# The output product of a scan block: one product in plain fp32 in place of a three-round split product

## The chip, the cores and the metric

One NeuronCore of a Trainium2 chip (trn2) runs the whole kernel. The metric is the device time of one execution in microseconds (us), the median of several runs. Lower is better.

## What is computed

A small language-model tower over 8 sequences of 1024 tokens with 512 channels. Cut to what matters here:

```python
h = W_adapted[x]                                   # 8 x 1024 x 512
z = layernorm(h)
B_ssm, C_ssm, delta_bias = split(z @ Wx)           # 128, 128, 32 columns
gate = sigmoid(z @ Wg + bg)
delta = softplus(delta_bias[..., :, None] + B_ssm[..., None, :])
hst = exp(d_t * A) * hst + d_t * d_t               # scan over 1024 tokens, 32 heads x 128 states
y = einsum('blhn,bln->blh', hs, C_ssm)
y_full = (y per head + z * Dp) * gate
h = h + y_full @ Wo                                # Wo is 512 x 512: the product that changes
h = h + ffn(top 128 tokens of layernorm(h))        # routed by a logit per token
```

## The kernel before, in words

Each engine runs its own list of instructions, and semaphores order them. The list is a row of passes `one(b)`, b from -1 to 9. A pass handles three sequences at once, each in another phase: `pre` (gather, layer norm, products with Wx and Wg) of sequence b+1, `ssm` (the scan) of sequence b, `post` (gate, product with Wo, second layer norm, router logit) of sequence b-1, and `ffn` of sequence b-2. Pass -1 has only `pre`, pass 1 is the first with `post`, passes 2 to 6 hold all four, pass 7 has no `pre`, pass 8 has only `post` and `ffn`, and pass 9 only `ffn`. In the trace pass 1 runs from about 290 to 430 us, passes 2 to 6 take about 205 us each from there, pass 7 runs from about 1474 to 1640, and pass 8 to about 1766.

A pass is a loop over 32 steps h, one per head of the scan. In each step TensorE makes `ps_z` for the next head (`next_z`, L659), which waits until ScalarE has read the last `ps_z` (`Exp`, L526). ScalarE does four functions of 128x1024 per head (L526, L476, L535, L482). VectorE does one scan of 128x1024 (L937). Between these stand the pieces of the other phases, placed by the step number. The eight tiles of 128 tokens of `post` have `post_step(t)` = 6 + 3t:

- step 6+3t: TensorE transposes the gated tile into `ps_b` (L710), and ScalarE copies it to `yt_hi` in fp32r, the rounded type that TensorE takes in one instruction per product (L556).
- step 7+3t: VectorE makes the remainder `yt_lo` = `ps_b` - `yt_hi` (L989), ahead of the scan of that step. TensorE, after its `next_z`, waits for it and calls `split_product` (L641): for each of four blocks of channels three instructions, hi x hi, lo x hi and hi x lo, twelve in all, each 128x512, into `ps_b`.
- step 8+3t: VectorE adds `ps_b` to the residual `q_h` (L1030) and starts the second layer norm.

In passes 2 to 7 TensorE's piece of the `ffn` follows the Wo product in the same step: products with W1 (L775) or with W2 (L782), both in plain fp32. Halfway through these passes ScalarE loads the table of Gelu, runs it and loads its own table back (L618, L619).

In pass -1 VectorE splits Wo itself into `wo_hi` (L1051) and `wo_lo` (L1054), from a staging place in the tile `x`.

Of the kernel before, what the change touches and what calls it, by code (L numbers as in the profile page):

```python
# [4 lines left out]
F32 = mybir.dt.float32  # L5
F32R = mybir.dt.float32r
I32 = mybir.dt.int32
ALU = mybir.AluOpType
ACT = mybir.ActivationFunctionType
AX = mybir.AxisListType  # L10

P = 128
B, L, DM = 8, 1024, 512
# [5 lines left out]
KC = DM // P  # L19
TILES = L // P  # L20
# [36 lines left out]
def post_step(t):  # L57

    return 6 + 3 * t
# [3 lines left out]
WO_STEP = 6  # L63

# [7 lines left out]
def build(nc, ids, W, delta_t, train_row, train_col, Wx, Wg, bg, Wo, A_t, Dp, Wr, br, W1, b1_t, W2, b2, out):  # L72
# [7 lines left out]
    with ctx:  # L80
        def sb(name, shape, dt=F32):
            return ctx.enter_context(nc.sbuf_tensor(name, shape, dt))

        def sem(name):
            return ctx.enter_context(nc.semaphore(name))
# [20 lines left out]
        wo_hi, wo_lo = sb("wo_hi", [P, KC, DM], F32R), sb("wo_lo", [P, KC, DM], F32R)  # L106
# [10 lines left out]
        a = sb("decay", [N, ASLOTS, L])  # L117
        x = sb("states", [N, 2, GROUP, L])
# [11 lines left out]
        yt_hi, yt_lo = sb("yt_hi", [P, KC, P], F32R), sb("yt_lo", [P, KC, P], F32R)  # L130
# [26 lines left out]
        ps_b = ctx.enter_context(nc.psum_tensor("ps_b", [P, DM], F32))  # L157
# [5 lines left out]
        s_const, s_ids, s_stage, s_wload = sem("const_loaded"), sem("ids_loaded"), sem("table_built"), sem("weights_loaded")  # L163
        s_iota, s_zero, s_setup, s_split, s_wsplit = (
            sem("iota_done"), sem("zero_done"), sem("setup_done"), sem("split_done"), sem("wo_split"))
# [22 lines left out]
        s_ym, s_yf, s_qt, s_yth, s_ytl = sem("y_gated"), sem("y_full"), sem("post_t"), sem("yt_hi_ready"), sem("yt_lo_ready")  # L188
        s_wo, s_h1, s_st2, s_mv2, s_ln2, s_rs2 = sem("wo_done"), sem("h1_ready"), sem("stats2_ready"), sem("mv2_ready"), sem("lnv2_ready"), sem("rstd2_ready")
# [14 lines left out]
        def wait(eng, s, value):  # L204

            if not isinstance(value, int) or value > 0:
                eng.wait_ge(s, value)
# [41 lines left out]
        def _(sp):  # L249
# [18 lines left out]
            sp.dma_start(x[:, 1, 2:4, :].rearrange("p a (b n) -> p (a b) n", n=DM),  # L268
# [197 lines left out]
        def _(act):  # L466
# [28 lines left out]
            def one(b, pre=False, ssm=False, before=False, post=False, ffn=False, careful=False):  # L495

                for h in range(H):
# [45 lines left out]
                    if pre:  # L543
                        for t in range(TILES):
                            n = TILES * (b + 1) + t
# [4 lines left out]
                    if post:  # L550
                        for t in range(TILES):
                            n = TILES * (b - 1) + t
                            if h == post_step(t):
                                wait(act, s_qt, n + 1)
                                wait(act, s_wo, n)
                                act.activation(yt_hi[:, :, :].rearrange("p k n -> p (k n)"), ps_b[:, :], ACT.Copy).then_inc(s_yth, 1)  # L556
                    if pre:
                        for t in range(TILES):
                            n = TILES * (b + 1) + t
# [68 lines left out]
        def _(pe):  # L628
# [5 lines left out]
            pe.wait_ge(s_split, 1)  # L634

            def split_product(psum, lhs_hi, lhs_lo, rhs_hi, rhs_lo, more=False):

                parts = [(lhs_hi, rhs_hi), (lhs_lo, rhs_hi), (lhs_hi, rhs_lo)]
                for k in range(KC):
                    for j, (lhs, rhs) in enumerate(parts):  # L640
                        last = pe.matmul(psum, lhs[:, k, :], rhs[:, k, :], start=(k == 0 and j == 0),  # L641
                                         stop=(k == KC - 1 and j == 2 and not more))
                return last

            def one(b, pre=False, ssm=False, before=False, post=False, ffn=False):
# [34 lines left out]
                for h in range(H):  # L680
# [48 lines left out]
                    if post:  # L729
                        for t in range(TILES):  # L730
                            n = TILES * (b - 1) + t
                            if h == post_step(t) + 1:
                                if isinstance(b, int) and b == 1 and t == 0:
                                    wait(pe, s_wsplit, 2)
                                wait(pe, s_ytl, n + 1)
                                split_product(ps_b[:, :], yt_hi, yt_lo, wo_hi, wo_lo).then_inc(s_wo, 1)
# [52 lines left out]
        def _(dve):  # L789
# [47 lines left out]
            wo_st = x[:, 1, 2:4, :].rearrange("p a (b n) -> p (a b) n", n=DM)  # L837
# [117 lines left out]
            def one(b, pre=False, ssm=False, before=False, post=False, ffn=False, careful=False):  # L955
# [17 lines left out]
                for h in range(H):  # L973
# [10 lines left out]
                    if post:  # L984
                        for t in range(TILES):
                            n = TILES * (b - 1) + t
                            if h == post_step(t) + 1:
                                wait(dve, s_yth, n + 1)
                                dve.tensor_tensor(yt_lo[:, :, :].rearrange("p k n -> p (k n)"), ps_b[:, :],  # L989
                                                  yt_hi[:, :, :].rearrange("p k n -> p (k n)").bitcast(F32), ALU.subtract).then_inc(s_ytl, 1)  # L990
# [58 lines left out]
                    if isinstance(b, int) and b == -1 and h == WO_STEP:  # L1049

                        dve.tensor_copy(wo_hi[:, :, :], wo_st).then_inc(s_wsplit, 1)  # L1051
                    if isinstance(b, int) and b == -1 and h == WO_STEP + 4:
                        dve.wait_ge(s_wsplit, 1)
                        dve.tensor_tensor(wo_lo[:, :, :], wo_st, wo_hi[:, :, :].bitcast(F32), ALU.subtract).then_inc(s_wsplit, 1)  # L1054
# [60 lines left out]
```

## Time and profile before

| | |
|---|---|
| median of 3 runs | 1864.13 us (1863.75 to 1867.52) |
| the profiled execution, its own time | 1864.22 us |
| its span, first to last instruction | 1862.5 us |
| busy, share of the span | TensorE 74%, VectorE 77%, ScalarE 73%, GpSimd 33% |
| mean granted TensorE clock | 0.83 of full speed |
| the chain that ended last | TensorE 48%, ScalarE 17%, issue 17%, VectorE 14% |

PE is TensorE's matmul side, PEld its weight loads, DVE is VectorE, ACT is ScalarE, POOL is GpSimd and SP is SyncE. Times within the trace run from the start of the span. The duration that the profile gives for one matmul contains its run through the array, which overlaps the next one, so the pitch of a stream is read from the differences between starts. "Idle before" is how long the engine stood still ahead of an instruction, and the name behind the arrow is who released it.

### The profile page before, as it was taken

Reading aid. Unit: us, or ns where it says so; the run is one execution under the profiler, and the core shown is the slowest. Engines: PE = TensorE matmul, PEld = TensorE weight load, DVE = VectorE, ACT = ScalarE, POOL = GpSimd, SP = SyncE. Lnnn points to the kernel's source line nnn. Section 1 sums busy time; section 2 is a strip of 40 time slices with the busy share of each in tenths; the row PEclk is TensorE's granted clock in tenths of the full one; section 3 lists DMA queues with packets and bytes.
Section 4 is the critical chain, followed back from the end, with each engine's and each line's share of the span. In section 5 each row is a group of like instructions: output and inputs, shape, how many; then the busy total and the mean of one; then the engine's idle time right before and its main releaser. Section 6 shows DMA issues by size and latency. Waiting matters only on the chain.

```text
span 1862.5 us, 27950 instructions
## 1 busy us (share of the span) xinstructions
PE 1384.3 (74%) x9218; PEld 956.4 (51%) x9218; DVE 1441.0 (77%) x1950; ACT 1357.5 (73%) x1993; POOL 617.8 (33%) x451
## 2 busy tenths in 40 slices
PE   1858768884799759994899759984999658837645
PEld 0635536662676437662676347652775336416332
DVE  6347679998797888888997898888797879983340
ACT  0479999996698759986798859985798759921101
POOL 3423125533443334424444334424353023212300
PEclk9978858985799859995899769995899659958858
DMA  3322123423255424543265425443265215425624
GB/s 115 125 74 78 41 77 108 136 85 103 70 187 166 129 80 137 176 153 113 78 205 153 129 92 158 148 149 115 80 204 157 93 34 165 162 77 159 201 63 131
DMA packets 140699, 228.31 MB, mean 123 GB/s; under 512 B 18241, under 2 KB 51521, under 8 KB 140517
## 3 DMA queue, kind: packets, MB, share of 16 engines
q1 hardware_dynamic: 128436, 205.02, 33.9%
q0 software_dynamic: 12080, 21.15, 4.6%
q8 instruction: 79, 1.29, 0.3%
q14 instruction: 104, 0.84, 0.2%
HBM read 156.74 MB, written 86.11 MB: 130 GB/s over the span
## 4 chain that ended last, share of the span: by engine, by line
PE 48%; ACT 17%; issue 17%; DVE 14%; DMA 2%; POOL 1%; ACTq 0%; DVEq 0%; SPq 0%; POOLq 0%
PE ps_t L641 8%; PE ps_b L641 8%; PE ps_z L659 6%; PE ps_p L641 5%; PE ps_f L782 5%; PE ps_f L775 4%; ACT u L526 4%; PE ps_y L672 4%; ACT decay L482 4%; ACT u L535 4%; DVE states L937 3%; DVE one_hot L895 2%; PE ps_b L710 2%; DVE one_hot L892 2%; PE ps_x L691 1%
## 5 line engine op out<-in xcount | busy, mean ns | idle before, releaser
L937 DVE TENSOR_TENSOR_SCAN states<-decay,states 128x1024 f32<-128x1024 f32 x256 | 623.8, 2437 | 53.6 <-ACT decay L482 52.8
L659 PE MATMUL ps_z<-db_parts,head_sel 64*128 64x512 f32 x512 | 217.2, 509 | 152.7 <-ACT u L526 134.9
L526 ACT ACTIVATE u<-ps_z 128x1024 f32<-128x1024 f32 x256 | 261.5, 1021 | 94.0 <-PE ps_z L659 71.9
L482 ACT ACTIVATE decay<-u,a_t 128x1024 f32<-128x1024 f32 x256 | 293.3, 1146 | 0.0
L476 ACT ACTIVATE states<-u 128x1024 f32<-128x1024 f32 x256 | 270.3, 1056 | 0.0
L535 ACT ACTIVATE u<-u 128x1024 f32<-128x1024 f32 x256 | 270.1, 1055 | 0.3
L434 POOL TENSOR_TENSOR q_xd<-q_xd,y_now 128x512 f32<-128x512 f32 x64 | 88.2, 1377 | 427.6 <-DMA q_xd<-skip 426.1
L659 PEld LDWEIGHTS ps_z<-db_parts,head_sel 64*128 64x128 f32 x512 | 88.3, 215 | 250.7 <-ACT u L526 176.9
L672 PE MATMUL ps_y<-states,c_now 128*32 128x128 f32 x4096 | 166.4, 313 | 39.3 <-DVE picked L963 35.8
L419 POOL TENSOR_TENSOR xn<-xn,dp_row 128x512 f32<-128x512 f32 x64 | 100.8, 1575 | 247.5 <-PE ps_x L691 247.3
L672 PEld LDWEIGHTS ps_y<-states,c_now 128*32 128x32 f32 x4096 | 123.7, 124 | 94.1 <-issue 55.8
L442 POOL TENSOR_TENSOR q_h<-q_h,x 128x512 f32<-128x512 f32 x64 | 90.2, 1410 | 208.5 <-DVE x L1040 208.5
L782 PE MATMUL ps_f<-ffn_w,hid 128*128 128x512 f32 x256 | 130.1, 634 | 16.5 <-DMA ffn_w<-W 12.0
L775 PE MATMUL ps_f<-fxt,ffn_w 128*128 128x128 f32 x1024 | 130.7, 282 | 6.1 <-DMA ffn_w<-W 2.9
L775 PEld LDWEIGHTS ps_f<-fxt,ffn_w 128*128 128x128 f32 x1024 | 124.8, 196 | 15.1 <-issue 7.3
L438 POOL TENSOR_TENSOR q_gate<-q_gate,q_xd 128x512 f32<-128x512 f32 x64 | 115.4, 1802 | 13.9 <-DMA q_gate<-gates 5.6
L641 PE MATMUL ps_t<-wg_hi,xt_hi 128*128 128x512 f32 x256 | 116.0, 453 | 0.0
L989 DVE TENSOR_TENSOR yt_lo<-ps_b,yt_hi 128x512 fp32r<-128x512 f32 x64 | 44.1, 689 | 92.3 <-ACT yt_hi L556 92.3
L556 ACT ACTIVATE yt_hi<-ps_b 128x512 fp32r<-128x512 f32 x64 | 38.2, 597 | 104.9 <-PE ps_b L710 104.9
L378 POOL DMA_INDIRECT emb<-W,id_now x64 | 106.7, 1667 | 19.7 <-issue 13.9
L641 PE MATMUL ps_b<-wo_hi,yt_hi 128*128 128x512 f32 x256 | 111.7, 436 | 1.4 <-DVE yt_lo L989 1.4
L963 DVE TENSOR_TENSOR picked<-ps_y,diag 128x512 f32<-128x512 f32 x128 | 86.5, 676 | 30.8 <-issue 18.5
(168 smaller groups left out, 2898.6 us busy)
## 6 DMA issues: line engine op xcount, KB each, us to landing
ffn_w<-W SPq DMA_DIRECT2D x128, 512.0 KB, 4.2
embedded<-emb SPq DMA_DIRECT2D x64, 256.0 KB, 2.4
skip<-xn SPq DMA_DIRECT2D x64, 256.0 KB, 3.2
gates<-gate SPq DMA_DIRECT2D x64, 256.0 KB, 4.2
q_xd<-skip SPq DMA_DIRECT2D x64, 256.0 KB, 3.9
q_gate<-gates SPq DMA_DIRECT2D x64, 256.0 KB, 4.3
q_h<-embedded SPq DMA_DIRECT2D x64, 256.0 KB, 2.8
normed<-x SPq DMA_DIRECT2D x64, 256.0 KB, 4.2
```

What stands on the lines that cost most here:

```text
L378: pool.indirect_dma_start(emb[:, t % 4, :], None, W, bass.IndirectOffsetOnAxis(id_now[:, t:t + 1], 0)).then_inc(s_g1[p % 2], 16)
L438: pool.tensor_tensor(q_gate[:, t % 2, :], q_gate[:, t % 2, :], q_xd[:, 0, :], ALU.mult).then_inc(s_yf, 1)
L476: act.activation(x[:, h // GROUP % 2, h % GROUP, :], u[:, h % USLOTS, :], ACT.Square).then_inc(s_xa, 1)
L482: act.activation(a[:, h % ASLOTS, :], u[:, h % USLOTS, :], ACT.Exp, scale=a_t[:, h:h + 1]).then_inc(s_a, 1)
L526: act.activation(now, z, ACT.Exp).then_inc(s_zr, 1)
L535: act.activation(now, now, ACT.Ln, bias=1.0).then_inc(s_d, 1)
L641: last = pe.matmul(psum, lhs[:, k, :], rhs[:, k, :], start=(k == 0 and j == 0), stop=(k == KC - 1 and j == 2 and not more))
L659: pe.matmul(ps_z[:, half, :], head_sel[:, h:h + 1].broadcast_to([2 * H, P]), db_parts[:, DM * half:DM * half + DM], start=False, stop=True ...
L672: last = pe.matmul(ps_y[BLK * q:BLK * q + BLK, P * j:P * j + P], cc[:, BLK * k:BLK * k + BLK], x[:, g % 2, :, BLK * k:BLK * k + BLK], star ...
L775: last = pe.matmul(ps_f[:, col:col + P], w[:, k, P * f:P * f + P], fxt[:, k, :], start=(k == 0), stop=(k == KC - 1))
L782: last = pe.matmul(ps_f[:, :], hid[:, f, :], w[:, j, :], start=(f == 0), stop=(f == FT - 1))
L937: dve.tensor_tensor_scan(s, a[:, h % ASLOTS, :], s, 0.0, ALU.mult, ALU.add).then_inc(s_scan, 1)
```

## The change

`yt_hi`, `yt_lo`, `wo_hi` and `wo_lo` go. One fp32 tile `yt` and one fp32 tile `wo` take their place. ScalarE's copy out of `ps_b` is now to plain fp32. VectorE makes no remainder of `yt`, and it doesn't split Wo. TensorE waits for the copy alone and runs four products in plain fp32, each of which is issued as two instructions, eight in place of twelve. Wo is loaded straight into `wo`, and TensorE waits once for that load at the start.

```diff
--- before.py
+++ after.py
@@ -60,8 +60,6 @@
 
 FLAG_STEP = 29
 
-WO_STEP = 6
-
 FX_STEP = 7
 
 def chunk_step(c):
@@ -103,7 +101,7 @@
         eps_c, br_c = small[:, 0:1], small[:, 1:2]
         wx_hi, wx_lo = sb("wx_hi", [P, KC, PROJ], F32R), sb("wx_lo", [P, KC, PROJ], F32R)
         wg_hi, wg_lo = sb("wg_hi", [P, KC, DM], F32R), sb("wg_lo", [P, KC, DM], F32R)
-        wo_hi, wo_lo = sb("wo_hi", [P, KC, DM], F32R), sb("wo_lo", [P, KC, DM], F32R)
+        wo = sb("wo", [P, KC, DM])
         ffn_w = sb("ffn_w", [P, 2, 1024])
 
         id_f, id_i = sb("id_f", [P, B * TILES]), sb("id_i", [P, B * TILES], I32)
@@ -127,7 +125,7 @@
         stats, mv, rstd = sb("stats", [P, 4, 6]), sb("mv", [P, 4, 2]), sb("rstd", [P, 4])
 
         q_gate, q_xd, q_h = sb("q_gate", [P, 2, DM]), sb("q_xd", [P, 1, DM]), sb("q_h", [P, 2, DM])
-        yt_hi, yt_lo = sb("yt_hi", [P, KC, P], F32R), sb("yt_lo", [P, KC, P], F32R)
+        yt = sb("yt", [P, KC, P])
         x2 = sb("x2", [P, 2, DM])
         stats2, mv2, rstd2 = sb("stats2", [P, 2, 6]), sb("mv2", [P, 2, 2]), sb("rstd2", [P, 2])
 
@@ -161,8 +159,8 @@
                     nc.scalar.engine: sem("act_passed")}
 
         s_const, s_ids, s_stage, s_wload = sem("const_loaded"), sem("ids_loaded"), sem("table_built"), sem("weights_loaded")
-        s_iota, s_zero, s_setup, s_split, s_wsplit = (
-            sem("iota_done"), sem("zero_done"), sem("setup_done"), sem("split_done"), sem("wo_split"))
+        s_iota, s_zero, s_setup, s_split= (
+            sem("iota_done"), sem("zero_done"), sem("setup_done"), sem("split_done"))
         s_tm, s_ta = sem("table_mm"), sem("table_stored")
 
         s_seed, s_cc, s_dbh, s_dbl = sem("z_seeded"), sem("cc_ready"), sem("db_hi"), sem("db_lo")
@@ -185,7 +183,7 @@
 
         s_qh = [sem("post_h_even"), sem("post_h_odd")]
         s_ql, s_qx = [sem("post_load_even"), sem("post_load_odd")], sem("post_load_xg")
-        s_ym, s_yf, s_qt, s_yth, s_ytl = sem("y_gated"), sem("y_full"), sem("post_t"), sem("yt_hi_ready"), sem("yt_lo_ready")
+        s_ym, s_yf, s_qt, s_yt = sem("y_gated"), sem("y_full"), sem("post_t"), sem("yt_ready")
         s_wo, s_h1, s_st2, s_mv2, s_ln2, s_rs2 = sem("wo_done"), sem("h1_ready"), sem("stats2_ready"), sem("mv2_ready"), sem("lnv2_ready"), sem("rstd2_ready")
         s_x2, s_lg, s_base = sem("x2_ready"), sem("logit_ready"), sem("base_ready")
         s_store = [sem("store_even"), sem("store_odd")]
@@ -265,7 +263,7 @@
             sp.dma_start(wx_st[:, :, 2 * N + H:PROJ], wx_v[:, :, 2 * N:2 * N + H]).then_inc(s_wload, 16)
             sp.dma_start(x[:, 1, 0:2, :].rearrange("p a (b n) -> p (a b) n", n=DM),
                          Wg.rearrange("(k p) n -> p k n", p=P)).then_inc(s_wload, 16)
-            sp.dma_start(x[:, 1, 2:4, :].rearrange("p a (b n) -> p (a b) n", n=DM),
+            sp.dma_start(wo[:, :, :],
                          Wo.rearrange("(k p) n -> p k n", p=P)).then_inc(s_wload, 16)
 
             sp.wait_ge(s_stage, 1)
@@ -553,7 +551,7 @@
                             if h == post_step(t):
                                 wait(act, s_qt, n + 1)
                                 wait(act, s_wo, n)
-                                act.activation(yt_hi[:, :, :].rearrange("p k n -> p (k n)"), ps_b[:, :], ACT.Copy).then_inc(s_yth, 1)
+                                act.activation(yt[:, :, :].rearrange("p k n -> p (k n)"), ps_b[:, :], ACT.Copy).then_inc(s_yt, 1)
                     if pre:
                         for t in range(TILES):
                             n = TILES * (b + 1) + t
@@ -632,6 +630,7 @@
             pe.matmul(ps_b[0:TRAIN, :], one_hot[0:TRAIN, 0, 0:TRAIN], deltas, start=True, stop=True)\
               .then_inc(s_tm, 1)
             pe.wait_ge(s_split, 1)
+            pe.wait_ge(s_wload, 64)
 
             def split_product(psum, lhs_hi, lhs_lo, rhs_hi, rhs_lo, more=False):
 
@@ -730,10 +729,10 @@
                         for t in range(TILES):
                             n = TILES * (b - 1) + t
                             if h == post_step(t) + 1:
-                                if isinstance(b, int) and b == 1 and t == 0:
-                                    wait(pe, s_wsplit, 2)
-                                wait(pe, s_ytl, n + 1)
-                                split_product(ps_b[:, :], yt_hi, yt_lo, wo_hi, wo_lo).then_inc(s_wo, 1)
+                                wait(pe, s_yt, n + 1)
+                                for k in range(KC):
+                                    last = pe.matmul(ps_b[:, :], yt[:, k, :], wo[:, k, :], start=(k == 0), stop=(k == KC - 1))
+                                last.then_inc(s_wo, 1)
                     if ffn:
                         if h < 2:
 
@@ -834,7 +833,6 @@
             dve.wait_ge(s_const, 144)
             wx_st = ffn_w[:, :, :].rearrange("p a b -> p (a b)")[:, 0:KC * PROJ].rearrange("p (k n) -> p k n", k=KC)
             wg_st = x[:, 1, 0:2, :].rearrange("p a (b n) -> p (a b) n", n=DM)
-            wo_st = x[:, 1, 2:4, :].rearrange("p a (b n) -> p (a b) n", n=DM)
             dve.tensor_copy(wx_hi[:, :, :], wx_st)
             link(dve.tensor_copy(wg_hi[:, :, :], wg_st))
             dve.tensor_tensor(wx_lo[:, :, :], wx_st, wx_hi[:, :, :].bitcast(F32), ALU.subtract)
@@ -981,13 +979,6 @@
                                 wait(dve, s_xth, n + 1)
                                 dve.tensor_tensor(xt_lo[:, :, :].rearrange("p k n -> p (k n)"), ps_x[:, :],
                                                   xt_hi[:, :, :].rearrange("p k n -> p (k n)").bitcast(F32), ALU.subtract).then_inc(s_xtl, 1)
-                    if post:
-                        for t in range(TILES):
-                            n = TILES * (b - 1) + t
-                            if h == post_step(t) + 1:
-                                wait(dve, s_yth, n + 1)
-                                dve.tensor_tensor(yt_lo[:, :, :].rearrange("p k n -> p (k n)"), ps_b[:, :],
-                                                  yt_hi[:, :, :].rearrange("p k n -> p (k n)").bitcast(F32), ALU.subtract).then_inc(s_ytl, 1)
                     if h >= 2 and ssm:
                         scan(b, h - 2)
                     if careful:
@@ -1046,12 +1037,6 @@
                                 dve.tensor_tensor_reduce(out=one_hot[:, 0:4, :].rearrange("p t c -> p (t c)"), in0=x2[:, q, :], in1=wr_row[:, :], scale=1.0,
                                                          scalar=br_c, op0=ALU.mult, op1=ALU.add,
                                                          accum_out=logit[:, t:t + 1]).then_inc(s_lg, 1)
-                    if isinstance(b, int) and b == -1 and h == WO_STEP:
-
-                        dve.tensor_copy(wo_hi[:, :, :], wo_st).then_inc(s_wsplit, 1)
-                    if isinstance(b, int) and b == -1 and h == WO_STEP + 4:
-                        dve.wait_ge(s_wsplit, 1)
-                        dve.tensor_tensor(wo_lo[:, :, :], wo_st, wo_hi[:, :, :].bitcast(F32), ALU.subtract).then_inc(s_wsplit, 1)
                     if pre and h == FLAG_STEP:
 
                         wait(dve, s_pe, TILES * (b + 2))
```

## Rows read from the trace of the kernel before

**Rows 1.** The page, part 1: busy us (share of the span) and instructions, by engine.

```profile
PE 1384.3 (74%) x9218; PEld 956.4 (51%) x9218; DVE 1441.0 (77%) x1950; ACT 1357.5 (73%) x1993; POOL 617.8 (33%) x451
```

**Rows 2.** The page, part 4: shares of the chain that ended last, by line.

```profile
PE ps_t L641 8%; PE ps_b L641 8%; PE ps_z L659 6%; PE ps_p L641 5%; PE ps_f L782 5%; PE ps_f L775 4%; ACT u L526 4%; PE ps_y L672 4%; ACT decay L482 4%; ACT u L535 4%; DVE states L937 3%; DVE one_hot L895 2%; PE ps_b L710 2%; DVE one_hot L892 2%; PE ps_x L691 1%
```

**Rows 3.** Busy time by stretch; columns in its first row.

```profile
core 0: us, PE busy (x) PEld busy (x) DVE busy (x) ACT busy (x) POOL busy (x), PEclk, DMA share, GB/s
290.00:436.00 146.00, 120.48 (x857) 83.54 (x845) 143.68 (x154) 134.34 (x200) 65.76 (x41) 0.90 0.35 118
905.00:1035.00 130.00, 123.81 (x892) 89.85 (x891) 111.97 (x125) 120.67 (x192) 53.60 (x34) 0.97 0.53 165
1474.00:1640.00 166.00, 116.55 (x886) 76.63 (x886) 144.08 (x187) 139.84 (x174) 38.46 (x28) 0.79 0.31 102
1640.00:1770.00 130.00, 78.69 (x380) 55.35 (x380) 65.30 (x141) 19.75 (x48) 35.22 (x31) 0.78 0.49 157
```

**Rows 4.** Waits in 905 to 1035: total us, times, longest.

```profile
PE ps_z L659 <- ACT u L526: 6.2, 2, 4.6
...
DVE yt_lo L989 <- ACT yt_hi L556: 9.7, 6, 3.2
```

**Rows 5.** TensorE in order of time: start, us, engine, line, what [idle before].

```profile
998.37 0.50 PE L641 MATMUL ps_b<-wo_hi,yt_hi 128*128 128x512 f32 x1
998.71 0.39 PE L641 MATMUL ps_b<-wo_hi,yt_lo 128*128 128x512 f32 x1
...
1001.21 0.59 PE L782 MATMUL ps_f<-ffn_w,hid 128*128 128x512 f32 x1
...
1001.21 1.88 PE L782 MATMUL ps_f<-ffn_w,hid 128*128 128x512 f32 x4
1003.02 0.72 PE L659 MATMUL ps_z<-db_parts,head_sel 64*128 64x512 f32 x2
```

**Rows 6.** ScalarE and TensorE in order of time, first half of a pass.

```profile
912.99 0.60 ACT L615 ACTIVATE fxt<-ps_f 128x512 f32<-128x512 f32 x1 [1.35 <-PE ps_f L761]
...
914.55 0.73 PE L659 MATMUL ps_z<-db_parts,head_sel 64*128 64x512 f32 x2 [1.60 <-ACT u L526]
...
979.35 1.15 ACT L583 ACTIVATE hid<-ps_f,b1s 128x128 f32<-128x128 f32 x4 [0.40 <-PE ps_f L775]
...
986.53 1.22 PE L659 MATMUL ps_z<-db_parts,head_sel 64*128 64x512 f32 x2 [4.59 <-ACT u L526]
```

**Rows 7.** ScalarE and VectorE in order of time, second half of that pass.

```profile
1003.78 1.02 ACT L526 ACTIVATE u<-ps_z 128x1024 f32<-128x1024 f32 x1 [0.89 <-PE ps_z L659]
...
1022.59 1.03 ACT L526 ACTIVATE u<-ps_z 128x1024 f32<-128x1024 f32 x1 [1.16 <-PE ps_z L659]
...
1037.80 0.69 DVE L1030 TENSOR_TENSOR q_h<-q_h,ps_b 128x512 f32<-128x512 f32 x1 [0.58 <-PE ps_b L641]
...
1040.17 1.02 ACT L526 ACTIVATE u<-ps_z 128x1024 f32<-128x1024 f32 x1 [1.06 <-PE ps_z L659]
```

**Rows 8.** VectorE's groups: busy us, mean ns, idle before and its releaser.

```profile
L989 DVE TENSOR_TENSOR yt_lo<-ps_b,yt_hi 128x512 fp32r<-128x512 f32 x64 | 44.1, 689 | 92.3 <-ACT yt_hi L556 92.3
...
L1051 DVE CAST wo_hi<-states 128x2048 fp32r<-128x2048 f32 x1 | 1.2, 1221 | 0.0
```

**Rows 9.** TensorE and ScalarE in order of time, the pass from 290.

```profile
350.06 0.41 PE L641 MATMUL ps_p<-wx_hi,xt_hi 128*128 128x320 f32 x1 [1.97 <-DVE xt_lo L982]
...
355.90 0.60 ACT L556 ACTIVATE yt_hi<-ps_b 128x512 fp32r<-128x512 f32 x1 [3.10 <-PE ps_b L710]
```

**Rows 10.** ScalarE in order of time, the pass from 1474.

```profile
1604.68 1.02 ACT L526 ACTIVATE u<-ps_z 128x1024 f32<-128x1024 f32 x1 [0.78 <-PE ps_z L659]
```

**Rows 11.** The chain in order of time, the pass from 1640: start, us, what.

```profile
1679.88 0.70 DVE yt_lo L989
...
1680.63 5.43 PE ps_b L641 x12
...
1728.94 3.41 PE ps_f L782 x4
```

## The prediction, made before the changed kernel was run

> **What bounds the kernel now.** I read the busy shares first [rows 1]: VectorE 77%, TensorE 74%, and ScalarE 73%. None of them is the bound by its share, and the change touches two: it takes work from the busiest and gives some to the second. So I took the chain that ended last [rows 2]. TensorE's lines lead it, and the Wo product itself (`ps_b` L641) has 8% of 1862.5 us, about 149 us. One product in its usual clock lasts 2.84 us (below), so some 50 of the 64 lie on the chain. The remainder `yt_lo` is not among its lines at all.
>
> Then the passes one by one [rows 3]. In the middle of pass 4 (905 to 1035 us) TensorE is busy 123.8 of 130 us, ScalarE 120.7 and VectorE only 112.0. In pass 1 (290 to 436) it is VectorE: 143.7 of 146. In pass 7 (1474 to 1640) no engine is full, and in pass 8 (from 1640) all are loose, and transfers set the pace.
>
> In the middle of pass 4 TensorE stands still for one thing only, the read of `ps_z` by ScalarE, 6.2 us in two waits [rows 4]. These two are at 914.55 (1.60) and at 986.53 (4.59, where ScalarE has the Gelu and its two table loads) [rows 6]. Between and behind them it never rests. Who is late at the joints? ScalarE waited for TensorE's transposes of the routed tokens (1.35) ahead of the first wait and for its W1 products (0.40) just ahead of the Gelu [rows 6]. After each Wo product behind the Gelu it waited for `ps_z` (0.89, 1.16, 1.06), and VectorE waited 0.58 us for the last tile's product [rows 7]. So even where TensorE waits for ScalarE, ScalarE is late because TensorE was. A longer Wo product goes to the end of the pass whole.
>
> **The change part by part.**
>
> *The product, the new price.* Before: the twelve start at 998.37 and the next operation starts at 1001.21, 2.84 us [rows 5]. Plain fp32 with the same shape is in the trace as the W2 product. Four instructions there last 1.88 us and one 0.59, so the pitch is (1.88 - 0.59)/3 = 0.43 us, and from the first start to the next operation it is 1.81 us, of which the last instruction has 1.81 - 3 x 0.43 = 0.52 [rows 5]. Eight take 7 x 0.43 + 0.52 = 3.53 us. The growth is 3.53 - 2.84 = **0.69 us** a tile. The ends: 8 x 0.43 = 3.44 gives 0.60, and 2 x 1.81 = 3.62 gives 0.78. Weight loads are in both numbers, since each instruction of both streams has one.
>
> The row says that a plain product costs 0.86 us against 0.227 us, (1001.21 - 998.71)/11, for one rounded instruction: nearly four of them. The Trainium skill ("FP8 and Floating Point Precision", TensorE Precision Notes) says that true fp32 takes four passes through the array, high and low halves each with each. By that rule the change exchanges three passes for four, and with 0.227 us a pass the growth would be 4 x 0.227 = 0.91 us a tile, against the 0.69 of the rows. The trace agrees with the four passes (0.86 against 4 x 0.227 = 0.91) and not quite with the time of one.
>
> *Passes 2 to 6*, eight tiles each, all of them on TensorE's unbroken stretch: 40 x 0.69 = **+27.6** (24.0 to 31.2).
>
> *VectorE's remainder.* It goes: 0.689 us each, 44.1 in all, and 92.3 us of idle time ahead of it, in which the scan of the step was queued behind it for ScalarE's `yt_hi` [rows 8]. In passes 2 to 6 that makes VectorE readier for work it isn't late with: nobody in rows 6 and 7 waits for it. TensorE's own wait for `yt_lo` is gone too, but between the copy and the product it has `ps_t` and others to do. Priced at 0. What is late next there is TensorE still.
>
> *Pass 1.* Here VectorE is full and doesn't wait; TensorE waited 1.97 us for VectorE's `xt_lo`, and for that reason ScalarE then waited 3.10 for TensorE [rows 9]. Eight remainders less are 8 x 0.69 = -5.5 at the most. ScalarE is busy 134.3 of 146 [rows 3] and soon takes over, and TensorE, 120.5 of 146, has room for its 5.5. I take **-4** (-5.5 to +1, the latter if the longer products meet the low clock there).
>
> *Pass 7.* After some of the products ScalarE waits for `ps_z` (0.78 at 1604.68) [rows 10], and at others it has heads in hand. I count four of eight tiles: 4 x 0.69, **+3** (0 to +6).
>
> *Pass 8.* The first tile is on the chain: 0.70 of `yt_lo` goes, and its twelve instructions took 5.43 us, in the low clock. Four plain ones took 3.41 in that clock, so eight take 6.82, +1.4 [rows 11]. With a tile or two more on the chain at 0.7 to 1.4 each: **+2** (0 to +5). Elsewhere the loads and stores between the tiles hide it.
>
> *The split of Wo.* The cast is one instruction of 1.22 us with `wo_lo` behind it, in pass -1, where VectorE has idle time [rows 8]. Nothing. The load goes to another place in the same order, and TensorE's new wait for it comes when VectorE's splitting, which waits for the same load, is done. Nothing. ScalarE's copy keeps its size.
>
> The sum: +27.6 - 4 + 3 + 2 = +28.6. On the profiled execution's 1864.2 us (span 1862.5), which is also the median of the runs within 0.1 us, that is **1893 us**. Its own range: 24.0 - 5.5 = +18.5 to 31.2 + 1 + 6 + 5 = +43, so 1883 to 1907.
>
> **The rivals.**
>
> *The Gelu's hold absorbs it.* TensorE stands 4.59 us ahead of 986.53. If it isn't late at the joint before, the growth of the four tiles between 914.55 and there vanishes: 5 x 4 x 0.69 = 13.8, and the time would be 1879. For it: that wait is in every full pass. Against: the 0.40 us for which ScalarE waited for TensorE right ahead of the Gelu [rows 6]. It decides if ScalarE's work there slips for another reason by over 0.40 + 2.8 us.
>
> *VectorE is the bound (faster).* If the scans, not TensorE, set the steps, each tile gives back 0.69: 64 x 0.69 = 44, so 1820; with pass 1's kind alone in passes 2 to 6 it would be less. For it: the highest share [rows 1], and 9.7 us of waits of `yt_lo` for ScalarE in the 130 us [rows 4], which put scans back. Against: VectorE is busy 112.0 of 130 there, TensorE 123.8 [rows 3]. It decides from the point where eight instructions take under 2.84 us, that is a pitch of 0.355, or where TensorE finds 0.69 us of rest in each tile.
>
> *The clock.* In the low clock (1.2 of 2.4 GHz) eight take 6.82 us, 3.3 more than 3.53. The stretch behind the Gelu's hold starts low, as 914.55 against 986.53 shows: the same two `ps_z` instructions, 0.73 against 1.22 us [rows 6]. If the first product behind it in each of five passes also fell into that, it would be 5 x 3.3 = 16 more: 1909. Against: the granted clock is 0.97 in 905 to 1035 [rows 3], and the change makes TensorE busier, not idler.
>
> **How the numbers follow.** The forecast 0.76, the Gelu's hold 0.11, the clock 0.06, faster 0.05, no change 0.02. A measurement of this kernel can tell about 0.2% (3.7 us) from no change. Faster 0.05, within it 0.03 (a hold and a help of VectorE together), slower 0.92. The range of 1880 to 1905 takes in most of the forecast's own and the edge of the hold's.
>
> **What would show it.** Eight instructions a tile, 3.5 us from the first to the next operation; TensorE's busy time up by some 40 us and VectorE's down by 44 to 47; passes 2 to 6 longer by 5.5 us each, pass 1 shorter by about 4; ScalarE's waits for `ps_z` longer, 1.6 to 1.9 us where they were 0.9 to 1.2; VectorE's scans starting earlier, waiting for ScalarE's decay. If the full passes grow by 2 to 3 us only, the Gelu's hold took the first half. If they shrink, VectorE was the bound. What would make it wrong is above all the assumption that a delay of TensorE reaches the end of the pass whole in all five.

## The result, and the profile after

The changed kernel takes 1891.22 us (median of 4 runs, 1888.32 to 1894.14) against 1863.94 us before, a ratio of 1.0143 with a 95% interval of 1.0122 to 1.0164. The forecast was 1893, range 1880 to 1905. The profiled execution took 1894.14 us, its span 1892.4, which is 29.9 us over the span of before.

The page after, part 1 and the lines of part 4, as [rows 1, 2] of before:

```profile
PE 1426.0 (75%) x8962; PEld 906.9 (48%) x8962; DVE 1392.5 (74%) x1884; ACT 1359.5 (72%) x1993; POOL 610.5 (32%) x451
...
PE ps_b L734 10%; PE ps_t L640 9%; PE ps_z L658 6%; PE ps_p L640 5%; PE ps_f L774 5%; PE ps_f L781 5%; PE ps_y L671 4%; ACT u L524 4%; ACT decay L480 3%; ACT u L533 3%; DVE states L935 3%; PE ps_b L709 2%; DVE one_hot L893 2%; DVE one_hot L890 2%; PE ps_f L754 1%
```

TensorE is busy for 41.7 us more, in 256 instructions less. VectorE is busy for 48.5 us less, and spends what it gained in waiting: in passes 3 to 6 its scans waited three times for ScalarE's decay, 6.2 us in all, and wait 31 times now, 56.3 us in all. The product has 10% of the chain where it had 8%.

The product in pass 4 and what it does to the neighbours, after, in order of time (TensorE, ScalarE ahead of the Gelu, TensorE behind it, ScalarE, VectorE), as [rows 5, 6, 7]:

```profile
1026.62 3.70 PE L734 MATMUL ps_b<-wo,yt 128*128 128x512 f32 x8
1030.15 1.88 PE L781 MATMUL ps_f<-ffn_w,hid 128*128 128x512 f32 x4
...
989.35 1.14 ACT L581 ACTIVATE hid<-ps_f,b1s 128x128 f32<-128x128 f32 x4 [1.32 <-PE ps_f L774]
...
996.52 1.22 PE L658 MATMUL ps_z<-db_parts,head_sel 64*128 64x512 f32 x2 [4.59 <-ACT u L524]
...
1014.23 1.02 ACT L524 ACTIVATE u<-ps_z 128x1024 f32<-128x1024 f32 x1 [1.59 <-PE ps_z L658]
...
1033.74 1.02 ACT L524 ACTIVATE u<-ps_z 128x1024 f32<-128x1024 f32 x1 [1.86 <-PE ps_z L658]
...
1052.01 1.02 ACT L524 ACTIVATE u<-ps_z 128x1024 f32<-128x1024 f32 x1 [1.75 <-PE ps_z L658]
...
1049.64 0.69 DVE L1021 TENSOR_TENSOR q_h<-q_h,ps_b 128x512 f32<-128x512 f32 x1 [1.89 <-PE ps_b L734]
```

From the start of the product to the next operation it is 1030.15 - 1026.62 = 3.53 us. ScalarE's three waits for `ps_z` were 0.89, 1.16 and 1.06 and are 0.70, 0.70 and 0.69 longer. Ahead of the Gelu ScalarE waits 1.32 us where it waited 0.40, and the wait of TensorE behind the Gelu is 4.59 us as before. VectorE waited 0.58 us for the last tile's product before and waits 1.89 us now.

A stretch of 130 us of pass 4, after, from its first product on; the second stretch in [rows 3] begins 2 us ahead of that product:

```profile
913.50:1043.50 130.00, 123.81 (x822) 82.11 (x819) 102.62 (x112) 116.75 (x182) 51.79 (x33) 0.97 0.52 163
```

TensorE is busy for 123.81 us in both, and ScalarE's and VectorE's times are lower: the engine that was full stays full.

How long is each pass? VectorE's product of `ident` with the logits stands once in each, at its end. Two of these rows before, and two after:

```profile
431.21 1.23 DVE L950 TENSOR_TENSOR one_hot<-ident,logit 128x1024 f32<-128x1024 f32 x1
642.15 1.23 DVE L950 TENSOR_TENSOR one_hot<-ident,logit 128x1024 f32<-128x1024 f32 x1
```

```profile
427.13 1.23 DVE L948 TENSOR_TENSOR one_hot<-ident,logit 128x1024 f32<-128x1024 f32 x1
640.91 1.23 DVE L948 TENSOR_TENSOR one_hot<-ident,logit 128x1024 f32<-128x1024 f32 x1
```

With these rows and the starts of the first and the fifth product a pass falls into three pieces. Times in us, sums over the passes 2 to 6:

| profiled execution | pass 1 ends | start to first product | first to fifth | fifth to end | pass 7 | pass 8 |
|---|---|---|---|---|---|---|
| before | 431.2 | 297.4 (56.2 to 63.2) | 338.2 (67.6 each) | 401.9 | 175.2 | 123.5 |
| changed | 427.1 | 301.4 (58.3 to 62.1) | 354.9 (70.4 or 71.9) | 413.7 | 176.5 | 123.2 |
| changed, second execution | 427.3 | 300.7 (57.0 to 62.2) | 356.5 (70.4 or 71.9) | 411.0 | 175.4 | 122.4 |

Each line is one profiled execution. The differences of the first two lines are -4.1, +4.0, +16.7, +11.8, +1.3 and -0.3, and 0.4 us lie behind pass 8: together 29.9, but for the rounding.

### The profile page after: what moved, and what is told of

It reads as the page before. It is cut to its first block, busy times and chain, and to the rows that moved or that the text cites. A ratio compares the mean times of both kernels' runs of the same rounds, so it can differ in the third digit from the quotient of the medians.

```text
span 1892.4 us, 27371 instructions
## 1 busy us (share of the span) xinstructions
PE 1426.0 (75%) x8962; PEld 906.9 (48%) x8962; DVE 1392.5 (74%) x1884; ACT 1359.5 (72%) x1993; POOL 610.5 (32%) x451
## 4 chain that ended last, share of the span: by engine, by line
PE 53%; ACT 16%; issue 15%; DVE 12%; DMA 2%; POOL 0%; ACTq 0%; DVEq 0%; SPq 0%; POOLq 0%
PE ps_b L734 10%; PE ps_t L640 9%; PE ps_z L658 6%; PE ps_p L640 5%; PE ps_f L774 5%; PE ps_f L781 5%; PE ps_y L671 4%; ACT u L524 4%; ACT decay L480 3%; ACT u L533 3%; DVE states L935 3%; PE ps_b L709 2%; DVE one_hot L893 2%; DVE one_hot L890 2%; PE ps_f L754 1%
## 5 line engine op out<-in xcount | busy, mean ns | idle before, releaser
L734 PE MATMUL ps_b<-wo,yt 128*128 128x512 f32 x512 | 240.7, 613 | 0.7 <-ACT yt L554 0.7
L417 POOL TENSOR_TENSOR xn<-xn,dp_row 128x512 f32<-128x512 f32 x64 | 95.8, 1497 | 259.3 <-PE ps_x L690 259.0
L734 PEld LDWEIGHTS ps_b<-wo,yt 128*128 128x128 f32 x512 | 94.2, 193 | 115.5 <-issue 114.4
L384 POOL DMA_INDIRECT emb<-adapted,row_now x64 | 81.6, 1275 | 104.8 <-DMA emb<-W,id_now 90.9
L980 DVE TENSOR_TENSOR xt_lo<-ps_x,xt_hi 128x512 fp32r<-128x512 f32 x64 | 44.1, 690 | 96.8 <-ACT xt_hi L547 96.8
```

The costliest lines, as they stand in the source:

```text
L734: last = pe.matmul(ps_b[:, :], yt[:, k, :], wo[:, k, :], start=(k == 0), stop=(k == KC - 1))
```

## The experiments

All ratios are to the kernel before, run beside the version on the same chip, with 95% intervals. A single version scatters by up to 1% (1854.25 to 1872.04 us in 23 runs of the kernel before on one chip). The piece from the first to the fifth product repeats to 0.1 us or falls into two lengths, and so says more than a total. All pieces are from one profiled execution of each version, two of the changed kernel.

**TensorE's part alone.**

```diff
+                                wait(dve, s_yt, n + 1)
+                                dve.tensor_tensor(rest[...], ps_b[:, :], yt[...], ALU.subtract).then_inc(s_rest, 1)
-                                wait(pe, s_yt, n + 1)
+                                wait(pe, s_rest, n + 1)
```

> TensorE's part alone: the plain product as in the changed kernel, with VectorE's remainder kept as an operation that nobody uses, and TensorE waiting for it as before. Theory (TensorE's growth of 0.69 us a tile reaches the end of the full passes whole, VectorE's relief is worth about 4 us and in pass 1 only): 4 us above the changed kernel, 1.016 to 1.018 of the kernel before, pass 1 as long as before or a little longer, passes 2 to 7 as in the changed kernel. Rival (VectorE's relief is worth something in every pass and hid part of the growth): 10 us or more above the changed kernel, over 1.021.

Measured: 1902.05 us, 1.0223 (1.0185 to 1.026). That is over the expected ratio, and taken alone it would speak for the rival. The pieces don't: pass 1 ends at 430.2, and the pieces of the full passes sum to 303.7, 354.9 and 414.1, where the changed kernel has 301.4, 354.9 and 413.7, and 300.7, 356.5 and 411.0 in its second execution. Pass 7 has 177.6 us and pass 8 125.1. So the remainder costs 3 us in pass 1, at most what the starts scatter by in the full passes, and 1 to 3 us each in passes 7 and 8, together 6 to 8 us and not 4. The two ratios, 1.0223 and the changed kernel's 1.0151 (below), are 13 us apart. What the pieces don't hold of that isn't explained; it is no more than the intervals allow.

**VectorE's part alone.**

```diff
-                                wait(pe, s_ytl, n + 1)
-                                split_product(ps_b[:, :], yt_hi, yt_lo, wo_hi, wo_lo).then_inc(s_wo, 1)
+                                wait(pe, s_yth, n + 1)
+                                split_product(ps_b[:, :], yt_hi, yt_hi, wo_hi, wo_lo).then_inc(s_wo, 1)
```

and VectorE's operation at L989 taken out.

> VectorE's part alone: three rounds of rounded products as before, twelve instructions, but no remainder: the rounded copy stands in its place in the second round, so the low part of y is left out. Theory: pass 1 is 4 us shorter, the full passes keep their length, 0.9975 to 0.999 of the kernel before. Rival (VectorE sets the steps in the full passes too): 0.69 us for each of 64 tiles, 1820 us, 0.976.

Measured: 1859.38 us, 0.9992 (0.9966 to 1.0018). Pass 1 ends at 427.0, 4.2 us earlier. The pieces are 297.2, 344.3 and 402.0. The middle one is 6.1 us over that of before, as four of five passes have 69.1 or 69.2 us for 67.6: a spell of the low clock of which the last section tells. The interval of the total doesn't exclude no change, and the rival's 1820 us are far off. In pass 1 of this kernel ScalarE, busy for 131.5 of 137 us, is as full as VectorE with 133.3, so more relief of VectorE alone would probably give little more:

```profile
290.00:427.00 137.00, 113.61 (x840) 79.94 (x838) 133.28 (x140) 131.54 (x198) 65.30 (x41) 0.93 0.35 119
```

**One more product ahead of the Gelu, and the same behind it.** The changed kernel with, for `1 <= t <= 4` or for `t >= 5`:

```diff
-                                for k in range(KC):
-                                    last = pe.matmul(ps_b[:, :], yt[:, k, :], wo[:, k, :], start=(k == 0), stop=(k == KC - 1))
+                                blocks = list(range(KC)) + ([0] if pre and ffn and 1 <= t <= 4 else [])
+                                for i, k in enumerate(blocks):
+                                    last = pe.matmul(ps_b[:, :], yt[:, k, :], wo[:, k, :], start=(i == 0), stop=(i == len(blocks) - 1))
```

> The changed kernel with one more plain product (two instructions, 0.86 us) in tiles 1 to 4 of the passes 2 to 6, ahead of ScalarE's Gelu; the output then holds one block twice. Theory: every one reaches the end, 5 x 4 x 0.86 = 17 us more than the changed kernel, about 1.0235 of the kernel before, and TensorE's wait behind the Gelu stays at 4.6 us. Rival (the Gelu's hold of 4.59 us takes them): the time of the changed kernel, 1.014 to 1.016, and the wait shrinks to about 1.2 us.

> The same extra product in tiles 5 to 7 of the passes 2 to 6, behind the Gelu; the output then holds one block twice. Both theories: 5 x 3 x 0.86 = 13 us more than the changed kernel, about 1.021 of the kernel before. It gives the price of an extra product where nothing could hide it, for comparison with the tiles ahead of the Gelu: 0.86 us a product if TensorE sets the pace, less if ScalarE or VectorE does.

Measured: ahead, 1908.65 us, 1.0256 (1.0219 to 1.0294); behind, 1902.59 us, 1.0226 (1.0188 to 1.0264). From the first to the fifth product the first kernel has 369.4 us, 14.5 more than the changed kernel, of which one more spell of the low clock makes 1.5: 13.0, against 5 x 3 x 0.86 = 12.9. From the fifth to the end it has 3.2 more, against 5 x 0.86 = 4.3. The second kernel has 12.3 more there, against 12.9. What is missing, 1.1 and 0.6, is about what the stretch right behind the Gelu's hold is shorter by: 31.7 us in the changed kernel, 30.6 and 31.0 here (more of this stretch in the section on the prediction). A product costs the same on either side of the Gelu, and TensorE's wait behind it stays 4.60 us with four more products ahead of it. Two of its five rows in the kernel with the products ahead:

```profile
572.19 0.73 PE L658 MATMUL ps_z<-db_parts,head_sel 64*128 64x512 f32 x2 [4.60 <-ACT u L524]
...
1005.73 0.77 PE L658 MATMUL ps_z<-db_parts,head_sel 64*128 64x512 f32 x2 [4.60 <-ACT u L524]
```

The Gelu's hold absorbs nothing: ScalarE comes to it as late as TensorE lets it.

**The changed kernel again.**

> The changed kernel once more, beside the others of this call: 1.012 to 1.017 of the kernel before. Its full passes should again fall into pieces of few lengths: from the first to the fifth product 70.4 us or 71.9 us (four products at 0.69 us more than the 67.6 of before, with or without a spell of the low clock), and 56 to 63 us from the start of a pass to its first product.

Measured: 1894.16 us, 1.0151 (1.0118 to 1.0184), with the pieces in the table above.

**Idle work in the waits at the start of a pass.** The pass starts differ by up to 7 us with the same work in them. Here TensorE is kept busy in its waits:

```diff
                             if h == pre_step(t):
+                                if ffn and t == 0:
+                                    wait(pe, s_lr, 2 * (b - 1))
+                                    for _ in range(7):
+                                        pe.matmul(ps_f[:, :], ident[:, :], wr_row[:, :], start=True, stop=True)
                                 wait(pe, s_xn, n + 1)
...
                         if h == 4:
+                            if pre:
+                                for _ in range(8):
+                                    pe.matmul(ps_f[:, :], ident[:, :], wr_row[:, :], start=True, stop=True)
                             wait(pe, s_es, b - 1)
```

> The kernel before (rounded products in three rounds) with idle work for TensorE in its two long waits for VectorE at the start of the passes 2 to 6: seven plain products of constants into a free bank ahead of the first, eight ahead of the second, none of them used. Theory (the start of a pass takes 56 to 63 us because TensorE comes out of its waits in the low clock, and by chance stays in it for a shorter or longer time): the granted clock is 1.0 from the end of the second wait on, the products with Wx and Wg there take 2.0 and 3.0 us in place of 3.6 and up to 4.8, the start takes 54 to 56 us in every pass, and the whole is 10 to 25 us faster, 0.987 to 0.995. Rival (the length of the start is set by VectorE's ranking and the transfers): no change, or slower by what the idle work outlasts the waits.

> The changed kernel with the same idle work. Theory: the same 10 to 25 us come off, 0.999 to 1.008 of the kernel before, and the growth of 0.69 us a tile stays: 27 to 30 us above the filled kernel with rounded products. Rival (part of the measured growth was a longer stay in the low clock, not the product): under 24 us above it.

Measured: on the kernel before 1865.46 us, 1.0004 (0.9983 to 1.0026), on the changed kernel 1896.63 us, 1.0164 (1.013 to 1.0199). Both miss the gain, and the first total is what its rival said: the starts sum to 298.6 and 305.0. The two medians are 31.2 us apart, and 28.3 without the filling; the two profiled spans are 23.7 apart. Tile by tile the growth is the same, as from the first to the fifth product they have 67.6 and 70.4 us in the passes without a spell of the low clock. So the growth by the product doesn't hang on the filling. Whether the clock is the cause and only the place was wrong, this leaves open. More of the same, nine and eleven:

> The kernel before with more idle work in the two waits at the start of the passes 2 to 6: nine and eleven plain products of constants in place of seven and eight, where 2.3 and 3.0 us of waiting were left and the granted clock still fell to one half behind the second. Theory (the low clock at the start of a pass follows what is left of the waits): the waits shrink to under 1 us, the clock stays up, 54 to 56 us from the start of a pass to its first product, 15 to 30 us less in all, 0.984 to 0.992. Rival (the clock falls there whatever stands in the waits): no change, or a few us slower.

Measured: 1868.03 us, 1.0009 (0.9994 to 1.0025), starts 301.2. No gain again, as its rival said. Its rows of TensorE in pass 3, and the stretches from 671.5 and from 685.5 (columns as in [rows 3], the granted clock third from the right):

```profile
681.56 0.38 PE L757 MATMUL ps_f<-weigh,ones 128*128 128x1 f32 x2 [0.38 <-DVE weigh L918]
681.88 0.73 PE L659 MATMUL ps_z<-db_parts,head_sel 64*128 64x512 f32 x2
...
686.67 3.22 PE L762 MATMUL ps_f<-slot_rhs,one_hot 128*128 128x4 f32 x16 [2.10 <-DVE slot_rhs L928]
689.82 1.94 PE L672 MATMUL ps_y<-states,c_now 128*32 128x128 f32 x32
691.69 1.22 PE L659 MATMUL ps_z<-db_parts,head_sel 64*128 64x512 f32 x2
```

```profile
671.50:685.50 14.00, 12.68 (x39) 6.42 (x38) 13.43 (x33) 10.04 (x12) 7.01 (x6) 1.00 0.24 76
685.50:694.00 8.50, 7.33 (x55) 6.19 (x56) 5.39 (x14) 1.11 (x3) 1.32 (x3) 0.60 0.11 32
```

The filling does hold the clock at 1.00, up to the next wait, 2.10 us for VectorE's slots. Behind that one it falls, and the sixteen narrow products, `ps_y` and `ps_z` run at half speed. What ran at full speed behind the two filled waits, such as the products with Wx, only came to this wait sooner.

**The Gelu's wait filled.** The kernel before with five products of constants ahead of `next_z` at `h == chunk_step(HALF)`, behind `wait(pe, s_hc, HALF // 2 * (b - 1))`.

> The kernel before with five plain products of constants in TensorE's wait of 4.6 us behind ScalarE's Gelu in the passes 2 to 6, and nothing else. Theory: the operations behind it run in the full clock (1.22, 1.11 and 5.1 us become 0.72, 0.66 and 3.1), 2 to 3 us less a pass, 10 to 15 us in all, 0.992 to 0.995. Rival (ScalarE sets the pace right behind its Gelu, and TensorE catches up before it is needed): under 3 us.

Measured: 1854.53 us, 0.9946 (0.9926 to 0.9967), and here the gain shows in the total. The last piece sums to 388.5 for 401.9, 2.7 us a pass. TensorE behind the Gelu in pass 2, and its stretch:

```profile
565.76 4.45 PE L704 MATMUL ps_f<-wr_row,ident 128*128 128x512 f32 x10
570.51 0.73 PE L659 MATMUL ps_z<-db_parts,head_sel 64*128 64x512 f32 x2 [0.30 <-ACT u L526]
571.17 0.66 PE L714 MATMUL ps_b<-ident,q_gate 128*128 128x128 f32 x4
```

```profile
571.00:577.00 6.00, 6.00 (x27) 3.53 (x29) 3.09 (x3) 5.94 (x11) 1.39 (x1) 1.00 0.60 175
```

The same six us of the kernel before, in pass 4:

```profile
986.50:992.50 6.00, 5.97 (x16) 4.45 (x17) 2.77 (x3) 5.94 (x10) 1.20 (x1) 0.50 0.61 178
```

**The plain product in pass 1 alone**, where VectorE is the full engine. Wo in plain fp32 lies in the buffer of the ffn weights, which is free until pass 2, and y in `fx`:

```diff
+                                if isinstance(b, int) and b == 1:
+                                    ...
+                                    for k in range(KC):
+                                        last = pe.matmul(ps_b[:, :], fx[:, P * k:P * k + P], w[:, k, :], start=(k == 0), stop=(k == KC - 1))
+                                else:
                                     split_product(ps_b[:, :], yt_hi, yt_lo, wo_hi, wo_lo).then_inc(s_wo, 1)
```

> Plain product without remainder in pass 1 alone, three rounds in all others (Wo in plain fp32 is loaded into the buffer of the ffn weights, which is free then). Theory (in pass 1 VectorE sets the pace): pass 1 ends 4 us earlier, the rest keeps its length, 0.997 to 0.999 of the kernel before. Rival (the 4 us of pass 1 come from elsewhere): no change.

Measured: 1861.41 us, 0.9984 (0.996 to 1.0008). Pass 1 ends at 426.7, 4.5 us earlier, and the total doesn't exclude no change. Then this with both fillings:

> The plain product in pass 1 alone, three rounds elsewhere, and the idle work of both fillings (nine and eleven at the start, five at the Gelu). The gains add if they don't hide each other: 4 + 15 to 30 + 10 to 15 us, 0.974 to 0.984. If the clock can't be held, 0.997 to 1.000.

Measured: 1849.20 us, 0.9909 (0.9891 to 0.9928): the 4 us and the Gelu's 13, and nothing from the start (302.0), so between the two ranges that were expected. Last, the wait in which the clock fell is filled as well, with two products into `ps_b`, which is free there:

```diff
                         if h == 5:
+                            if pre:
+                                wait(pe, s_h1, TILES * (b - 1))
+                                for _ in range(2):
+                                    pe.matmul(ps_b[:, :], ident[:, :], wr_row[:, :], start=True, stop=True)
                             wait(pe, s_rv, b - 1)
```

> The fastest version so far (plain product in pass 1 alone, idle work in the two waits at the start of a pass and behind the Gelu) with two more plain products of constants where TensorE waits 2.1 us for VectorE's slots and where the granted clock fell in spite of the two filled waits ahead of it. Theory (the low clock follows the last unfilled wait): the products with the slots take 2.1 us in place of 3.2 to 3.6, the start of a pass 54 to 57 us in place of 59 to 62, 10 to 20 us less than that version, 0.980 to 0.986 of the kernel before. Rival (the clock falls in the slots' products themselves, or the start isn't set by TensorE): the time of that version, 0.989 to 0.993.

Measured: 1846.96 us, 0.9899 (0.9872 to 0.9925). The starts are 57.7 to 58.5 us now, all five alike, 290.0 in sum for 302.0, and the full passes differ by 1 us at most. The kernel in pass 3, for comparison with the rows above, and its stretch:

```profile
677.51 1.88 PE L783 MATMUL ps_b<-wr_row,ident 128*128 128x512 f32 x4
679.48 1.95 PE L787 MATMUL ps_f<-slot_rhs,one_hot 128*128 128x4 f32 x16
681.36 1.08 PE L680 MATMUL ps_y<-states,c_now 128*32 128x128 f32 x32
682.37 0.72 PE L667 MATMUL ps_z<-db_parts,head_sel 64*128 64x512 f32 x2
```

```profile
677.50:691.00 13.50, 13.40 (x121) 9.44 (x120) 12.43 (x26) 9.48 (x16) 4.28 (x6) 1.00 0.14 41
```

The theory's range for the total, 0.980 to 0.986, is missed, and so is its 54 to 57 us for a start; the ratio lies in the rival's range. The gain shows in the pieces alone: 12.0 us less in the starts than without the third filling, of which 4.6 are lost to three more spells of the low clock in the second pieces and 4.5 to longer passes 7 and 8, where both kernels do the same. The intervals of the two totals overlap. This version is the fastest, some 19 us under the kernel before and, by the two ratios, some 45 under the changed one.

## Why the prediction was right, and where not

The price of the product: forecast 3.53 us for 2.84, from the W2 product's rows alone. Measured: 3.54 us in 35 of the 40 products of passes 2 to 6, and 3.63 in the first of each pass, which had 2.94 before. The growth is 0.69 us in both. A plain product of 0.86 us is 3.8 rounded ones of 0.227. The Trainium skill gives four passes for true fp32 ("FP8 and Floating Point Precision", TensorE Precision Notes), and the trace is near that; a sum by this count alone, 0.91 us a tile, would have been 0.22 too high.

That it reaches the end of the full passes whole: forecast +27.6, measured 16.7 + 11.8 = +28.5 in the two pieces that hold it. That the sums agree so closely is partly luck, as two effects of the clock nearly cancel in them. In each of the five passes every stretch from one product to the next, and from the last one to the end, is 0.65 to 0.70 us longer, together 27.5, when the two are set apart. Two spells of the low clock in the middle pieces add 3.0. And behind the Gelu's hold TensorE is in the low clock for a shorter time. Before and after in pass 4, and after in pass 5, the first operation behind the hold and the bias product (the starts 986.53 and 996.52 of pass 4 stand above):

```profile
993.45 0.49 PE L728 MATMUL ps_t<-bias_g,ones_r 64*128 64x512 f32 x1
```

```profile
1003.20 0.50 PE L727 MATMUL ps_t<-bias_g,ones_r 64*128 64x512 f32 x1
...
1213.67 0.93 PE L658 MATMUL ps_z<-db_parts,head_sel 64*128 64x512 f32 x2 [4.60 <-ACT u L524]
1219.25 0.49 PE L727 MATMUL ps_t<-bias_g,ones_r 64*128 64x512 f32 x1
```

That is 6.92, 6.68 and 5.58 us for the same work. Over the five passes it is 33.7 before and 31.7 after, so 2.0 less, and 29.0 in the second execution. The five executions with rounds in the full passes and an open hold have 33.7 to 34.2, the six with the plain product 29.0 to 32.1: the changed product gives 2 to 5 us back here, which the prediction hadn't. Why the low clock ends sooner there isn't shown.

The kernels with an extra product on either side of the Gelu show the mechanism by themselves, at 0.86 us a product. The reason given in the prediction, ScalarE's 0.40 us of waiting ahead of the Gelu, is the wait that grew to 1.32.

VectorE's relief: forecast 0 in the full passes and -4 in pass 1. In the full passes it is 0 within the scatter. On the chain that ended last the remainder was nowhere in passes 2 to 6; it had 1.9 us there in pass 1, 0.04 in pass 7 and 0.70 in pass 8. Pass 1 ends 4.1 us earlier (4.2 without the longer product, 4.5 with the plain one in pass 1 alone), but 1.1 us of this lies ahead of its first product, which starts anywhere from 294.6 to 298.6 us in the fourteen executions. From there to its end pass 1 takes 131.9 to 134.3 us in the five that keep the remainder in it and 129.7 to 132.4 in the nine that don't, 133.9 against 130.9 and 132.4 in the kernel before and the changed one. The relief is some 3 us, with a scatter of 2 to 3 us in each kind.

Two terms were mis-sized. Pass 7 was +3 and measured +1.3 and +0.2 in two executions, pass 8 was +2 and measured -0.3 and -1.1. With the remainder kept, the two passes are 1.1 and 1.9 us longer than in the changed kernel, so a relief larger than the 0.04 and 0.70 us that the remainder had of the chain there may be part of it. But kernels in which these passes are those of before have 174.4 to 178.1 and 120.4 to 123.5 us for them, and the scatter is as large as the terms: the cause stays open.

One term was missing, the start of the pass. It went from 297.4 to 301.4 with no change in its work. Starts in kernels with rounds sum to 295 to 298 without filling there, and in kernels with the plain product to 296 to 305. The products with the slots divide it. Ahead of them the sum went from 233.2 to 237.8 (233.7 in the second execution), behind them from 64.2 to 63.5 (67.1). The two executions have the surplus in different places, which speaks for chance, but isn't proof. So the total of 1891 against 1893 rests on luck too: 4 us too much in passes 7 and 8 stand against the 4 us of the starts.

The scatter of the starts goes with the clock. In the kernel before, the start of pass 2 and that of pass 4:

```profile
431.21:494.46 63.25, 35.46 (x209) 23.18 (x209) 49.22 (x99) 35.20 (x45) 16.98 (x18) 0.55 0.22 71
850.70:906.88 56.18, 30.53 (x208) 19.25 (x208) 47.70 (x98) 34.39 (x44) 21.57 (x19) 0.64 0.31 94
```

Behind the products with the slots the stretch takes 9.8 to 15.5 us in all other kernels and 10.0 to 11.5 in that of the last experiment, 56.0 in sum for 69.7 without the third filling. That the low clock behind this wait makes most of the scatter is what the experiment shows, in one execution.

## What to carry to other kernels

Taking an operation from the engine with the highest busy share was worth nothing in the passes where another engine never waits: go through the joints pass by pass, and ask who is late at the place where the full engine does wait. A plain fp32 product of this shape costs 3.8 rounded ones here, so three rounds win in the passes in which TensorE is full, and the plain product wins some 3 us in the one in which VectorE is. Idle products in TensorE's waits can pay: 2.7 us a pass in the wait right ahead of work that sets the pace, and nothing at the start of the pass as long as a later wait of 2.1 us was open.

## What the runs showed of the hardware

TensorE's granted clock falls to one half behind short waits too: 2.1 us for VectorE's slots in the filled kernel, after which 16 narrow products took 3.22 us for 1.95. It fell in the second piece of a pass as well, behind four short transposes and a wait of 1.60 us, in some passes and not in others. In the changed kernel, pass 3 (from 710) had it:

```profile
705.00:710.00 5.00, 3.40 (x20) 2.72 (x19) 3.65 (x4) 3.23 (x4) 3.11 (x3) 0.89 0.15 47
710.00:715.00 5.00, 5.00 (x19) 3.68 (x19) 3.41 (x3) 4.94 (x10) 0.52 (x1) 0.77 0.03 3
```

Each such spell cost 1.5 us. Of the five full passes of a profiled execution none had one in the kernel before, two in the changed one, four in that without the remainder, and all five in the fastest one. These spells and the starts (up to 7 us a pass) could make up the runs' scatter of up to 1%; as only the profiled runs have a trace, this isn't shown.
